# Two gated blocks, one core: who adds the expert mixes of tiles five and six, and when O of a late unit is taken

### What is the reference?

```python
# step 3, attention (16 heads, 4 of keys and values)
scores = einsum('bkgqd,bksd->bkgqs', q, k) * scale
attn = softmax(scores); out = einsum('bkgqs,bksd->bkgqd', attn, v)
x = x + tanh(g_xattn[1]) * (out @ Wo.T)
# step 4, experts, on flat = layernorm(x)
scores = softmax(flat @ router_weight.T + router_bias)
topk_w, topk_idx = top_k(scores, 8)
w_sum = topk_w.sum(-1, keepdims=True)
w_dense = zeros((T, E)).at[arange(T)[:, None], topk_idx].add(topk_w)
x = x + tanh(g_ffn[1]) * (flat * w_sum + w_dense @ expert_bias)
```

### What was edited?

The fifth tile (number 4) is no longer copied by ScalarE and added by GpSimd: VectorE adds both halves from PSUM, behind the last choice. The sixth tile (number 5) uses other PSUM banks (3 and 4), and GpSimd adds it behind two waits: for the last choice (`wt_ok`) and for the scaling of tile 6 by VectorE (`base_ok`). The stores wait for counts that fit. Besides, in the loop over the units VectorE's `take_out` comes before the low half of the last unit.

```diff
 # sync engine
-            for i in range(2, 6):
+            for i in range(2, 4):
                 sp.wait_ge(pf_ok, 2 * i - 2)
                 sp.dma_start(out_d[i * P:(i + 1) * P, :], x_tile(i)).then_inc(out_st, 16)
             sp.wait_ge(fin_ok, 6)
+            sp.dma_start(out_d[4 * P:5 * P, :], x_tile(4)).then_inc(out_st, 16)
+            sp.wait_ge(pf_ok, 6)
+            sp.dma_start(out_d[5 * P:6 * P, :], x_tile(5)).then_inc(out_st, 16)
+            sp.wait_ge(fin_ok, 8)
             sp.dma_start(out_d[6 * P:7 * P, :], x_tile(6)).then_inc(out_st, 16)
             for half in range(2):
                 hs = slice(half * 512, (half + 1) * 512)
-                sp.wait_ge(fin_ok, 7 + half)
+                sp.wait_ge(fin_ok, 9 + half)
 # TensorE
             expert_turn(5, 5)
-            pe.wait_ge(ev_ok, 5)
-            expert_mix(7, 5, 0)
-            pe.wait_ge(ev_ok, 6)
-            expert_mix(0, 5, 1)
+            expert_mix(3, 5, 0)
+            expert_mix(4, 5, 1)
             keep_busy(6)
...
             expert_turn(1, 7)
+            pe.wait_ge(ev_ok, 5)
             expert_mix(3, 6, 0)
+            pe.wait_ge(ev_ok, 6)
             expert_mix(4, 6, 1)
-            pe.wait_ge(ev_ok, 7)
+            pe.wait_ge(fin_ok, 5)
             expert_mix(7, 7, 0)
-            pe.wait_ge(ev_ok, 8)
+            pe.wait_ge(fin_ok, 6)
             expert_mix(0, 7, 1)
 # ScalarE
             def take_mix(at, i, half):
-                n = 2 * (i - 2) + half
+                n = 2 * min(i - 2, 2) + half
...
-            take_mix(7, 4, 0)
-            take_mix(0, 4, 1)
             expert_weights(5, 5)
             expert_scale(5)
-            take_mix(7, 5, 0)
-            take_mix(0, 5, 1)
+            take_mix(3, 5, 0)
+            take_mix(4, 5, 1)
 # VectorE
+                if m >= LAG:
+                    take_out(m - LAG)
                 if m == NU - 1:
...
                     minus(p_lo[:, m % 2, :], p32[:, m % 2, :], p_hi[:, m % 2, :]).then_inc(plo_ok, 1)
-                if m >= LAG:
-                    take_out(m - LAG)
...
             choose(6, 2)
+            add_mix(7, 4, 0)
+            add_mix(0, 4, 1)
             dve.wait_ge(wt_ok, 8)
 # GpSimd
             def add_taken(i, half):
-                n = 2 * (i - 2) + half
+                n = 2 * min(i - 2, 2) + half
...
             choose_rest(5)
-            add_taken(4, 0)
-            add_taken(4, 1)
+            pool.wait_ge(wt_ok, 8)
+            pool.wait_ge(base_ok, 4)
             add_taken(5, 0)
             add_taken(5, 1)
```

### What does the profiler show before the change?

How to read it: one execution, slowest core, us unless ns; L and a number is a source line. 1 busy time by engine, 2 the same in 40 slices (tenths; PEclk the granted TensorE clock), 3 DMA queues, 4 the chain that set the end, 5 groups by cost and what they waited for, 6 DMA issues and landing times.

```text
span 1025.3 us, 18696 instructions
## 1 busy us (share of the span) xinstructions
PE 995.7 (97%) x7256; PEld 555.7 (54%) x7256; DVE 642.0 (63%) x1089; ACT 654.3 (64%) x745; POOL 652.6 (64%) x368
## 2 busy tenths in 40 slices
PE   8999999999999999999999999999999999989896
PEld 4555444444455555555555565665655555555463
DVE  6989948754214556556565665665665665667666
ACT  5776625341213678767678776677876677787764
POOL 4468678532100479866678966678876667787855
PEclk9999999999999999999999999999999999999999
DMA  9986673753223799999999999999999999999994
GB/s 335 251 308 218 211 236 119 172 100 62 44 64 116 159 216 257 207 235 196 204 205 214 213 224 196 208 209 214 205 212 221 194 213 202 162 193 193 199 183 144
DMA packets 526156, 197.79 MB, mean 193 GB/s; under 512 B 484580, under 2 KB 511908, under 8 KB 526068
## 3 DMA queue, kind: packets, MB, share of 16 engines
q1 hardware_dynamic: 507860, 175.26, 84.4%
q10 hardware_dynamic: 18208, 21.34, 7.4%
HBM read 59.50 MB, written 13.63 MB: 71 GB/s over the span
## 4 chain that ended last, share of the span: by engine, by line
PE 79%; POOL 5%; DMA 4%; SPq 3%; DVE 3%; ACT 2%; issue 2%; ACTq 0%; DVEq 0%; POOLq 0%
PE ps L587 34%; PE ps L845 13%; PE ps L803 11%; PE ps L868 10%; PE ps L870 5%; PE ps L823 3%; DMA region_o<-region_y 2%; POOL region_y L1885 2%; SPq L559 1%; SPq L553 1%; PE ps L609 1%; ACT p L1349 1%; DVE p_max L1709 1%; POOL x_res L1885 1%; POOL region_c L1885 1%
## 5 line engine op out<-in xcount | busy, mean ns | idle before, releaser
L1885 POOL TENSOR_TENSOR region_y<-p,region_b 128x1536 f16<-128x1536 f32 x127 | 394.2, 3105 | 233.3 <-ACT region_b L1060 217.2
L1349 ACT ACTIVATE p<-ps,p_max 128x1536 f32<-128x1536 f32 x128 | 197.0, 1539 | 141.8 <-DVE p_max L1709 131.5
L1709 DVE TENSOR_REDUCE p_max<-ps 128x1 f32<-128x1536 f32 x128 | 224.7, 1755 | 71.3 <-PE ps L823 44.1
L868 PE MATMUL ps<-region_q,region_c 128*128 128x192 f16 x1536 | 208.5, 247 | 12.9 <-DMA region_o<-region_y 3.8
L1060 ACT ACTIVATE region_b<-p 128x1536 f16<-128x1536 f32 x128 | 189.7, 1482 | 24.4 <-DMA region_c<-region_b 16.1
L870 PE MATMUL ps<-region_q,region_o 128*128 128x96 f16 x1536 | 203.2, 206 | 0.0
L845 PE MATMUL ps<-region_q,region_c 128*128 128x512 f16 x768 | 187.5, 380 | 0.2 <-issue 0.2
L868 PEld LDWEIGHTS ps<-region_q,region_c 128*128 128x128 f16 x1536 | 150.5, 98 | 35.8 <-issue 10.6
L870 PEld LDWEIGHTS ps<-region_q,region_o 128*128 128x128 f16 x1536 | 150.6, 98 | 11.9
L587 PE MATMUL ps<-region_w,region_q 128*128 128x512 f16 x576 | 134.9, 379 | 0.0
L803 PE MATMUL ps<-ln_t,region_w 128*128 128x512 f16 x576 | 131.6, 379 | 0.0
(11 more groups left out here) (172 smaller groups left out, 1224.4 us busy)
## 6 DMA issues: line engine op xcount, KB each, us to landing
stage<-ctx_in SPq DMA_DIRECT2D x16, 512.0 KB, 4.6
stage<-ctx_t_in SPq DMA_DIRECT2D x15, 512.0 KB, 8.8
stage<-wo_in ACTq DMA_DIRECT2D x16, 384.0 KB, 4.6
k_scratch<-region_o SPq DMA_DIRECT2D x12, 384.0 KB, 6.5
stage<-wq_in ACTq DMA_DIRECT2D x12, 384.0 KB, 4.0
x_res<-x_in SPq DMA_DIRECT2D x8, 512.0 KB, 9.0
stage<-ft_in SPq DMA_DIRECT2D x8, 512.0 KB, 5.1
stage<-wb_in SPq DMA_DIRECT2D x8, 512.0 KB, 5.7
```

What stands on the lines that cost most here:

```text
L868: nc.tensor.matmul(bank(6, VW), pt_hi[:, m % PT, i, :], v_head[:, b, i, :], start=i == 0, stop=False, skip_group_check=True)
L1349: nc.scalar.activation(p32[:, m % 2, :], rows, ACT.Exp, bias=p_max[:, m % 4:m % 4 + 1], accum_out=den[:, m % 4:m % 4 + 1]).then_inc(e32_ok, 1)
L1709: nc.vector.reduce_max(p_max[:, m % 4:m % 4 + 1], rows, axis=AX, negate=True).then_inc(max_ok, 1)
L1885: return nc.gpsimd.tensor_tensor(out, a, b, op)
```

### How fast was the old version?

| what | value |
|---|---|
| time, median of 3 | 1027.29 us (1026.82 to 1027.74) |
| profiled execution, its time and span | 1027.15 us, 1025.3 us |
| TensorE, VectorE, ScalarE, GpSimd busy | 97%, 63%, 64%, 64% |
| last choice (two tiles), VectorE | 1011.15 to 1017.37 us |
| its operations mscale, ascale, w_tok, x_bias | 1.05, 1.18, 1.18, 1.23 us |
| the same mscale for one tile, at 1009.36 us | 0.20 us |
| end of the choice to the first addition of tile 6 | 1017.37 to 1019.33 us |
| last three stores issued | 1020.93, 1021.78 and about 1022.4 us |
| DMA at 1022.0 to 1022.5 us | busy 1.03, 410 GB/s |
| DMA at 1024.0 to 1024.5 us, the last with data | busy 0.87, 336 GB/s |

### What happened to the run time?

The edit hardly moved the run time (-0.28%).

| | before | after |
|---|---|---|
| median of 12 runs each | 1028.89 us | 1025.84 us |
| ratio, 95% interval | 1 | 0.9972 (0.9963 to 0.9982) |
| profiled execution: time, span | 1027.15 us, 1025.3 us | 1025.26 us, 1023.5 us |
| last choice | 1011.15 to 1017.37 us, 6.22 us | 1010.73 to 1013.07 us, 2.34 us |
| start of the last choice to the end of the span | 14.15 us | 12.77 us |

The timed gain is 0.28% (0.18% to 0.37%), about 2.9 us of 1028.89 (1.9 to 3.8). The three executions known when the forecast was made had a median of 1027.29 us; with nine more it is 1028.89. The profiled pair differs by 1.8 us of span.

The account below looks back on a forecast made before the run. In the last 40 us TensorE, VectorE and the output stores were taken to bound the kernel in turn; 0.7 us from the swap and about 1.0 us at the end made about 1.7 us: 1025.6 us, range 1024.2 to 1026.8.

Parts of the forecast that it names:

- the swap: Third unit from the end: most of TensorE's 1.10 us wait for O goes, a transpose wait comes; 0.7 us gained.
- the moved mixes: The end, from the last choice on: 3.85 - 1.54 us shrinks, after GpSimd additions and longer drain, to about 1.0 us gained.
- The choice: Last choice on VectorE: four operations of 1.05 to 1.23 us take about 0.2 without GpSimd's additions; it ends 3.85 us earlier.
- The strongest other side: Last choice: slow for its own small operands, so 1.54 us of additions and longer drain remain; about 1029.5 us, no own chance.
- What is given back: After the choice: VectorE's two additions cost 1.54 us, GpSimd's sixth tile starts late, final stores take 4.1 us instead of 2.7.

### Why was the prediction right?

The kernel got faster by 0.28% (0.18% to 0.37%): 1025.84 us, where 1025.6 us had been forecast within 1024.2 to 1026.8. The gain comes chiefly from GpSimd's additions no longer running beside VectorE's last choice (the pick of 8 of 64 experts for tiles 6 and 7), which took 2.34 us instead of 6.22; 1.4 of these 3.9 us reached the end.

That the time was met so closely is in part luck. The forecast took 1.7 us off 1027.29, the median of three executions; the median of twelve is 1028.89. From there the same 1.7 us would have given 1027.2 us, outside the range. A base 1.6 us too low and a gain 1.2 us too small (2.9 us timed) nearly cancelled. Inside the sum, too, two errors offset each other: taking O before the last low half (the swap) was put at 0.7 us and gave 0.26 in the profiles, the moved mixes were put at 1.0 and gave 1.4, together 1.6 us. The most likely outcome had been "within 0.2%" (0.55); the measured one was given 0.38.

- **The choice.** Forecast: four small operations of the choice last 1.05 to 1.23 us because GpSimd adds at the same time; without that the choice is 3.85 us shorter. Measured: they take 0.15 to 0.23 us, and the choice takes 2.34 us instead of 6.22, which is 3.88 less. Cause shown: with four GpSimd additions of 128x512 that nobody needs put beside the choice of the changed kernel, three of these operations took 1.17 to 1.23 us again, each ending within 0.12 us of an addition's end, the choice took 5.54 us, and the way from the start of the choice to the end of the program grew by 3.16 us. The Trainium skill, SBUF — State Buffer, "SBUF: two separate sides", says that VectorE and GpSimd share one pair of SBUF ports as an exclusive lock, held for a whole instruction, and that a VectorE operation needs it in a two-port mode or, beside a GpSimd operation that reads SBUF, with two SBUF inputs. The trace agrees: the product of two SBUF inputs (`ascale`) took 1.18 us beside the additions and 0.16 without, while VectorE's additions with one input in PSUM took 2.73 us for four beside GpSimd's, no longer each than without them (1.40 for two). Whether the two slow operations with a single large input (`mscale` and the cast) were in a two-port mode, no run here shows.
- **The strongest other side**, that the choice is slow for its own small operands, and the change costs 2 us: ruled out, as the same operations on the same operands took 0.15 to 0.23 us.
- **What is given back.** Forecast: two more additions on VectorE, GpSimd's tile 5 behind a scaling, and 1.57 MB of stores at the end instead of 1.05 MB leave 1.0 of the 3.85 us. Measured: from the end of the choice to the last data it took about 9.5 us instead of 7.1. So 3.9 became 1.4 us (14.15 to 12.77 us from the start of the choice to the end; 12.73 with the moved mixes alone). The forecast does not write out how its terms come to 1.0; it was 0.4 us too pessimistic. About 0.3 of that is the two additions: the scaling behind them began 1.24 us after the choice, not 1.54. The stores drained in 4.0 us where 4.1 was forecast.
- **Where the rest went, shown in one trace.** With the store of tile 6 put in front of the store of tile 5 the stretch from the start of the choice to the end shrank by another 1.21 us, to 11.56. So the changed kernel's end hung on stores held for GpSimd. The time of that kernel (ratio 0.998, 0.9966 to 0.9994, on another chip) shows no further gain and is too coarse to exclude it.
- **The swap.** Forecast: TensorE's 1.10 us wait for O goes, but the last low half's transpose, due near 997.7 us, leaves only 0.7. The mechanism was right: TensorE waited 0.86 us for that transpose and went on at 997.86 us. The size was not: counted from the row maximum of the last unit, TensorE began that unit 0.41 us earlier (14.79 us instead of 15.20), and 0.26 us was left at the choice. It also varies by execution. From that row maximum to the last choice it took 27.92 and 27.93 us in two executions without the swap. With it, it took 27.66 and 27.73 us where TensorE waited for the transpose, and 27.16 us twice where the transpose was issued some 2 us earlier, landed in time, and ScalarE's copies set the next limit (0.36 us). So 0.19 to 0.77 us, and alone it can't be measured in the time (ratio 0.9995, 0.9978 to 1.0012).
- **What the forecast left out: the TensorE clock.** Before, TensorE idled 2.6 us during the choice and was granted 0.50, the lower of its two levels (1.2 of 2.4 GHz), from about 1017.5 to 1020.6 us, so that the mixes of the last two tiles came later. With the shorter choice the clock stayed at 1.00 until these mixes were made. With the swap alone the clock fell about 1.5 us later behind the choice, and from the start of the choice to the end it took 13.59 us, 0.56 less than before with the same program. So up to 0.56 of the 1.4 us may be this, which would leave 0.8 for the rest; no run changed the clock alone, so the share is not shown.
- **What stays open.** The two traces differ by 1.8 us of span, 1.4 for the mixes, 0.26 for the swap and 0.16 ahead of both; the timed gain is 1.9 to 3.8 us. The moved mixes alone measured 0.9987 (0.9972 to 1.0002) and the swap alone 0.9995, together some 1.8 us, but too wide to settle it. The profiled execution of the kernel before was one of its fastest (1027.15 us, against a median of 1028.89), that of the changed kernel nearer its median (1025.26 against 1025.84); why a typical execution of the kernel before takes longer was not found.

### What carries over to other kernels?

Where small VectorE operations last as long as GpSimd's instructions and end when these end, move GpSimd's work out of that stretch; an addition read from PSUM on VectorE did not suffer. Then look at what the moved work holds back: here 2.5 of the 3.9 us were lost again, 1.2 of them, by one trace, to stores queued behind the tile that now finishes last. Count a removed wait only up to the next one that arrives, here in two executions a transpose issued some 5.4 us ahead and in two others ScalarE's copies. And compare a forecast gain with the measured gain, not only the two times: a base from three executions was 1.6 us off.

### What was not expected of the hardware?

A VectorE operation on two columns, 0.15 us by itself, took 1.23 us beside a GpSimd addition of 128x512. With the same program at the end, the granted TensorE clock fell to 0.50 at different moments (about 0.1 us behind the end of the last choice in one execution, 1.6 us in another), and the end differed by 0.56 us.
